# A transformer layer on one core: a short weight group with high and low parts side by side, chunk outputs copied a step earlier, and new orders between images

## The diff under test

In layer 1 the short second group has at most 64 columns in use. Its weights are stored as high (64) and low (64) columns side by side (W1T), so that each of the three row groups takes two matmuls in place of three. The two halves of the resulting rows are added afterwards: ScalarE copies the lower half (HTOP), VectorE adds the upper one (HSUM), ScalarE takes the relu and VectorE the low part, which lie on top of each other in one tile (H2T). Layer 2 takes H2T in one matmul, with the second weights stored twice. The short group is computed first, before the wide one.

In the heads' loop a chunk's value matmuls go from 3, 3 and 2 blocks in three steps to 2 in each of four steps, the first of them behind the transposes; the copy of the chunk's output goes to the step that ends it. The orders between images change for TensorE, ScalarE and VectorE.

```diff
@@ heads' loop, TensorE @@
-        if g >= 4 and g % 4 > 0:
+        if 4 <= g < STEPS and g % 4 > 0:
+            values(i, g // 4 - 1, 2 * (g % 4), 2 * (g % 4) + 2)
+        elif STEPS < g < STEPS + 4:
             values(i, g // 4 - 1, *((0, 3), (3, 6), (6, 8))[g % 4 - 1])
         if 0 <= g < STEPS:
             turn(i, g)
+            if g >= 4 and g % 4 == 0:
+                values(i, g // 4 - 1, 0, 2)
             if projection(g):
                 project(i, *projection(g))
@@ layers 1 and 2, TensorE @@
-            for m in range(2):
-                if q >= 1:
-                    wait("b_h2lo", i, 2 * (q - 1) + m + 1)
-                n = 0
-                for k in range(3):
-                    if m == 0:
-                        wait("b_h1lo", i, 3 * q + k + 1)
-                    K = P if k < 2 else 2 * TAIL + 2
-                    for w, hh in ((W1H, H1H), (W1L, H1H), (W1H, H1L)):
-                        mm = pe.matmul(pa[m][:, :], w[0:K, k, m * P:(m + 1) * P], hh[q % 2][0:K, k, :],
-                                       start=(n == 0), stop=(n == 8))
-                        n += 1
-                mm.then_inc(S["b_l1"], 1)
+            else:
+                wait("b_h2sum", i, q)
+            rows = [P, P, 2 * TAIL + 2]
+            for k, K in enumerate(rows):
+                wait("b_h1lo", i, 3 * q + k + 1)
+                w = W1T[0:K, k, :, :].rearrange("p a b -> p (a b)")
+                pe.matmul(pa[1][:, :], w, H1H[q % 2][0:K, k, :], start=(k == 0), stop=False)
+                mm = pe.matmul(pa[1][:, :], w, H1L[q % 2][0:K, k, :], start=False, stop=(k == 2))
+            mm.then_inc(S["b_l1"], 1)
+            if q >= 1:
+                wait("b_h2lo", i, 2 * q)
+            for k, K in enumerate(rows):
+                pe.matmul(pa[0][:, :], W1H[0:K, k, :], H1H[q % 2][0:K, k, :], start=(k == 0), stop=False)
+                pe.matmul(pa[0][:, :], W1L[0:K, k, :], H1H[q % 2][0:K, k, :], start=False, stop=False)
+                mm = pe.matmul(pa[0][:, :], W1H[0:K, k, :], H1L[q % 2][0:K, k, :], start=False, stop=(k == 2))
+            mm.then_inc(S["b_l1"], 1)
...
-            for m in range(2):
-                K = P if m == 0 else TAIL + 2
-                pe.matmul(py[:, :], W2S[0:K, m, :], H2H[0:K, m, :], start=(m == 0), stop=False)
-                mm = pe.matmul(py[:, :], W2S[0:K, m, :], H2L[0:K, m, :], start=False, stop=(m == 1))
-            mm.then_inc(S["b_l2"], 1)
+            pe.matmul(py[:, :], W2S[:, 1, :], H2T[:, :], start=True, stop=False)
+            pe.matmul(py[:, :], W2S[:, 0, :], H2H[:, :], start=False, stop=False)
+            pe.matmul(py[:, :], W2S[:, 0, :], H2L[:, :], start=False, stop=True).then_inc(S["b_l2"], 1)
@@ heads' loop, ScalarE and VectorE: the copy of a chunk @@
-        if g >= 8 and g % 4 == 0:
-            ck = g // 4 - 2
+        if g >= 7 and g % 4 == 3:
+            ck = g // 4 - 1
@@ layer 1, ScalarE @@
-            for m in range(2):
-                wait("b_l1", i, 2 * q + m + 1)
-                if q >= 1 and m == 0:
-                    wait("b_l2", i, q)
-                act.activation(M["H2H"][:, m, :], pa[m][:, :], ACT.Relu).then_inc(S["b_h2hi"], 1)
+            wait("b_l1", i, 2 * q + 1)
+            if q >= 1:
+                wait("b_h2sum", i, q)
+            act.activation(M["HTOP"][:, :], pa[1][D:P, :], ACT.Copy).then_inc(S["b_h2top"], 1)
+            wait("b_h2sum", i, q + 1)
+            if q >= 1:
+                wait("b_l2", i, q)
+            act.activation(M["H2T"][0:D, :], M["HSUM"][:, :], ACT.Relu).then_inc(S["b_h2hi"], 1)
+            wait("b_l1", i, 2 * q + 2)
+            act.activation(M["H2H"][:, :], pa[0][:, :], ACT.Relu).then_inc(S["b_h2hi"], 1)
@@ layer 1, VectorE @@
-            for m in range(2):
-                wait("b_h2hi", i, 2 * q + m + 1)
-                dve.scalar_tensor_tensor(out=M["H2L"][:, m, :], in0=pa[m][:, :], scalar=0.0,
-                                         in1=f32(M["H2H"][:, m, :]), op0=ALU.max, op1=ALU.subtract)\
-                   .then_inc(S["b_h2lo"], 1)
+            wait("b_h2top", i, q + 1)
+            if q >= 1:
+                wait("b_h2lo", i, 2 * q - 1)
+            dve.tensor_tensor(M["HSUM"][:, :], pa[1][0:D, :], M["HTOP"][:, :], ALU.add).then_inc(S["b_h2sum"], 1)
+            wait("b_h2hi", i, 2 * q + 1)
+            dve.scalar_tensor_tensor(out=M["H2T"][D:P, :], in0=M["HSUM"][:, :], scalar=0.0, in1=f32(M["H2T"][0:D, :]),
+                                     op0=ALU.max, op1=ALU.subtract).then_inc(S["b_h2lo"], 1)
+            wait("b_h2hi", i, 2 * q + 2)
+            dve.scalar_tensor_tensor(out=M["H2L"][:, :], in0=pa[0][:, :], scalar=0.0, in1=f32(M["H2H"][:, :]),
+                                     op0=ALU.max, op1=ALU.subtract).then_inc(S["b_h2lo"], 1)
@@ orders between images, the part of the network on TensorE @@
-        V2 B5 V3 B6 B7 V4 V5 F0 F1 V6 V7 L0 F2 F3 Q0 L1 L10 Q1 L2 L20 L11 L12 L21 L3 Q2 L22 L13 P0 L23 P1 Y0 Q3
+        V1 V2 V3 B6 V4 B7 V5 V6 F0 V7 F1 L0 F2 F3 Q0 L1 L10 L2 L11 L20 L3 Q1 L12 L21 Q2 L22 L13 P0 L23 P1 Y0 Q3
```

More of the change, by code:

```diff
@@ L48 @@
     "b_tok": 8, "b_copy": 8, "b_stat": 16, "b_var": 7, "b_std": 1, "b_sel": 1, "b_scale": 8, "b_feat": 1, "b_ft": 4,
-    "b_ftc": 4, "b_l0": 12, "b_h1hi": 12, "b_h1lo": 12, "b_l1": 8, "b_h2hi": 8, "b_h2lo": 8, "b_l2": 4, "b_yf": 4,
+    "b_ftc": 4, "b_l0": 12, "b_h1hi": 12, "b_h1lo": 12, "b_l1": 8, "b_h2top": 4, "b_h2sum": 4, "b_h2hi": 8, "b_h2lo": 8, "b_l2": 4, "b_yf": 4,
     "b_yt": 1, "b_add": 1, "b_back": 8, "b_out": 8, "b_store": 32,
@@ L83, in build @@
         W0 = sb("W0", [NF, 3, P], F32R)
-        W1H = sb("W1H", [P, 3, 2 * P], F32R)
-        W1L = sb("W1L", [P, 3, 2 * P], F32R)
+        W1H = sb("W1H", [P, 3, P], F32R)
+        W1L = sb("W1L", [P, 3, P], F32R)
+        W1T = sb("W1T", [P, 3, 2, D], F32R)
         W2S = sb("W2S", [P, 2, P], F32R)
@@ L110, in build @@
             "ident": ident, "b_qk": b_qk, "b_v": b_v, "bo_all": bo_all, "ramp": ramp, "iota": iota,
-            "W0": W0, "W1H": W1H, "W1L": W1L, "W2S": W2S,
+            "W0": W0, "W1H": W1H, "W1L": W1L, "W1T": W1T, "W2S": W2S,
         }
@@ L152, in build @@
                      (iota[:, :], iota_d), (w0r[:, :], w0), (w0m[:, :], w0mask), (w1r[:, :], w1),
-                     (w2r[:, :, :], w2)]
+                     (w2r[:, 0, :], w2[:, 0, :]), (w2r[0:D, 1, :], w2[0:D, 1, :]), (w2r[D:P, 1, :], w2[0:D, 1, :])]
             raw_q = raw[:, :].rearrange("p (a b) -> p a b", b=P)[:, :, 0:D]
+            w1m = w1r[:, :].rearrange("p (k m n) -> p k m n", k=3, m=2)
             with nc.Block() as block:
@@ L188, in _ @@
                     act.activation(w0h[:, :], w0r[:, :], ACT.Copy).then_inc(s_w_hi, 1)
-                    act.activation(W1H[:, :, :].rearrange("p a b -> p (a b)"), w1r[:, :], ACT.Copy)\
-                       .then_inc(s_w_hi, 1)
+                    act.activation(W1H[:, :, :], w1m[:, :, 0, :], ACT.Copy).then_inc(s_w_hi, 1)
+                    act.activation(W1T[:, :, 0, :], w1m[:, :, 1, 0:D], ACT.Copy).then_inc(s_w_hi, 1)
                     act.activation(W2S[:, :, 0:4], w2r[:, :, 0:4], ACT.Copy).then_inc(s_w_hi, 1)
@@ L206, in _ @@
                     dve.tensor_scalar(b_qk[0:D, :], b_qk[0:D, :], QSCALE, None, ALU.mult)
-                    dve.wait_ge(s_w_hi, 6)
+                    dve.wait_ge(s_w_hi, 7)
                     dve.tensor_tensor(w0l[:, :], w0r[:, :], f32(w0h[:, :]), ALU.subtract).then_inc(s_small, 1)
-                    dve.tensor_tensor(W1L[:, :, :].rearrange("p a b -> p (a b)"), w1r[:, :],
-                                      f32(W1H[:, :, :].rearrange("p a b -> p (a b)")), ALU.subtract)
+                    dve.tensor_tensor(W1L[:, :, :], w1m[:, :, 0, :], f32(W1H[:, :, :]), ALU.subtract)
+                    dve.tensor_tensor(W1T[:, :, 1, :], w1m[:, :, 1, 0:D], f32(W1T[:, :, 0, :]), ALU.subtract)
                     dve.tensor_tensor(W2S[:, :, 4:8], w2r[:, :, 0:4], f32(W2S[:, :, 0:4]), ALU.subtract)
@@ L228, in build @@
                                    (12 * KB, "H1L0", [P, 3, 512], F32R), (18 * KB, "H1L1", [P, 3, 512], F32R),
-                                   (24 * KB, "H2H", [P, 2, 512], F32R), (28 * KB, "H2L", [P, 2, 512], F32R),
+                                   (24 * KB, "H2H", [P, 512], F32R), (26 * KB, "H2L", [P, 512], F32R),
+                                   (28 * KB, "H2T", [P, 512], F32R),
+                                   (68 * KB, "HTOP", [D, 512], F32), (70 * KB, "HSUM", [D, 512], F32),
                                    (32 * KB, "X1", [P, CT, HW], F32), (48 * KB, "FT", [NF, 2 * HW], F32R),
@@ L275 @@
 EDGES = {
-    "tensor": """T0 T1 T2 E65 E66 E67 T3 T4 T5 T6 T7 O0 O1 O2 O3 O4 O5 O6 O7 U0 U1 B0 U2 B1 U3 B2 U4 B3 U5 U6 B4 U7 V0 V1
-        V2 B5 V3 B6 B7 V4 V5 F0 F1 V6 V7 L0 F2 F3 Q0 L1 L10 Q1 L2 L20 L11 L12 L21 L3 Q2 L22 L13 P0 L23 P1 Y0 Q3
+    "tensor": """T0 T1 E65 E66 E67 T2 T3 T4 T5 T6 T7 O0 O1 O2 O3 O4 O5 O6 O7 U0 U1 B0 B1 B2 U2 U3 B3 V0 U4 U5 B4 B5 U6 U7
```

(13 more changed lines are left out.)

## The computation

```python
xs = ln_c(x).reshape(N, 512, 1024).transpose(0, 2, 1)
q, k, v = xs @ Wq.T + bq, xs @ Wk.T + bk, xs @ Wv.T + bv     # 8 heads of 64
attn = softmax(q @ k.T / 8)                                  # per head, 1024 x 1024
x = x + (attn @ v @ Wo.T + bo)                               # reshapes left out
t = tokens(x); u = ln_t(t)
x_ge = features(u)               # 2 positions used, 5 of 160 entries filled
for i in range(3):               # two networks, add and sub, 160 wide
    h = h @ W[i].T + b[i]
    if i < 2: h = relu(h)
y = where(m_add, y_add, where(m_sub, y_sub, x_ge))           # entries 100, 101
out = u + one_hots(round(y)); x = t + out
```

## The kernel as it stood

| | before |
|---|---|
| median of 3 runs | 2641.2 us (2638.88 to 2643.03) |
| profiled execution, its own time | 2638.7 us |
| span in the profile | 2636.9 us |
| granted TensorE clock, mean | 0.989 |
| TensorE busy | 2510.1 us (95%), 13344 matmuls |
| VectorE, ScalarE, GpSimd busy | 1909.7 (72%), 1721.2 (65%), 890.0 us (34%) |
| chain that ended last | TensorE 79%, VectorE 11%, ScalarE 5% |

### One profiled run, no edit

One profiled execution on the slowest core, in us unless ns is written; L12 is line 12 of the kernel. 1 busy time (PEld: TensorE's weight loads), 2 busy tenths in 40 slices (PEclk: granted clock), 3 DMA queues, 4 the chain that ended last, 5 costly groups with the idle time before them and its releaser, 6 DMA issues.

```text
span 2636.9 us, 37209 instructions
## 1 busy us (share of the span) xinstructions
PE 2510.1 (95%) x13344; PEld 2053.7 (78%) x13344; DVE 1909.7 (72%) x3507; ACT 1721.2 (65%) x3048; POOL 890.0 (34%) x804
## 2 busy tenths in 40 slices
PE   4999999999999999999999999999999999999986
PEld 3788777887788777887778878788787887778874
DVE  4677767777677776778767786677867777677763
ACT  3677547775477755777367773677736776477753
POOL 0244403444144431444314433144422444134430
PEclk9999999999999999999999999999999999999997
DMA  6222313232033411234123331232412223123310
GB/s 253 62 73 63 140 33 87 70 111 102 17 92 84 128 65 48 80 77 132 49 65 77 76 124 45 76 75 67 151 33 69 76 69 140 33 81 76 83 50 32
DMA packets 79941, 215.14 MB, mean 82 GB/s; under 512 B 9968, under 2 KB 10256, under 8 KB 74000
## 3 DMA queue, kind: packets, MB, share of 16 engines
q1 hardware_dynamic: 79760, 212.77, 26.9%
HBM read 103.68 MB, written 25.17 MB: 49 GB/s over the span
## 4 chain that ended last, share of the span: by engine, by line
PE 79%; DVE 11%; ACT 5%; issue 2%; POOL 1%; DMA 1%; SPq 0%; ACTq 0%; DVEq 0%
PE pT L486 14%; PE pJ L452 10%; PE pO L501 9%; PE pO L502 9%; PE pS L473 7%; PE pS L474 7%; PE pa L549 5%; PE po L625 5%; PE pv L598 5%; PE pv L452 2%; DVE PL L834 2%; ACT PH L716 2%; ACT PR L685 1%; DVE b_stats L996 1%; DVE nmax L805 1%
## 5 line engine op out<-in xcount | busy, mean ns | idle before, releaser
L409 POOL TENSOR_SCALAR PR<-PR,rinv 128x1024 f32<-128x1024 f32 x512 | 575.3, 1124 | 1237.0 <-DVE rinv L809 1237.0
L834 DVE TENSOR_TENSOR PL<-pT,PH 128x512 fp32r<-128x512 f32 x1024 | 658.5, 684 | 326.4 <-ACT PH L716 324.5
L716 ACT ACTIVATE PH<-pT 128x512 fp32r<-128x512 f32 x1024 | 557.4, 598 | 359.9 <-PE pT L486 348.0
L805 DVE TENSOR_REDUCE nmax<-pS 128x1 f32<-128x1024 f32 x512 | 622.5, 1216 | 33.7 <-PE pS L474 25.6
L685 ACT ACTIVATE PR<-pS,nmax 128x1024 f32<-128x1024 f32 x512 | 574.7, 1123 | 4.7 <-DVE nmax L805 1.5
L486 PEld LDWEIGHTS pT<-ident,PR 128*128 128x128 f32 x4096 | 475.4, 141 | 99.8 <-POOL PR L409 37.5
L486 PE MATMUL pT<-ident,PR 128*128 128x128 f32 x4096 | 534.6, 273 | 12.7 <-POOL PR L409 10.6
L501 PE MATMUL pO<-PH,VS 128*128 128x512 f32 x1024 | 410.3, 401 | 14.6 <-DVE OT L825 14.6
L473 PE MATMUL pS<-KHL,QS 128*128 128x512 f32 x1024 | 415.7, 406 | 4.6 <-ACT PR L685 2.2
L502 PE MATMUL pO<-PL,VS 128*128 128x512 f32 x1024 | 406.8, 397 | 0.0
L474 PE MATMUL pS<-KHL,QS 128*128 128x512 f32 x1024 | 402.2, 393 | 0.0
(11 more groups left out here) (151 smaller groups left out, 3023.1 us busy)
## 6 DMA issues: line engine op xcount, KB each, us to landing
KHL<-HL SPq DMA_DIRECT2D x192, 256.0 KB, 3.6
X<-in_x SPq DMA_DIRECT2D x64, 512.0 KB, 6.9
WQ<-wqk_split SPq DMA_DIRECT2D x64, 512.0 KB, 4.3
QS<-HL SPq DMA_DIRECT2D x192, 128.0 KB, 3.0
WO<-wo_split SPq DMA_DIRECT2D x16, 1024.0 KB, 7.3
out<-X SPq DMA_DIRECT2D x16, 1024.0 KB, 4.3
KHL<-wv_split SPq DMA_DIRECT2D x14, 1024.0 KB, 8.9
KHL<-KHL SPq DMA_DIRECT2D x16, 512.0 KB, 4.2
```

The source lines that it names most:

```text
L409: pool.tensor_scalar(PR[g % 2][:, :], PR[g % 2][:, :], M["rinv"][:, g:g + 1], 1.0, ALU.mult, ALU.mult)\
L716: act.activation(PH[ck % 2][:, 4 * half:4 * half + 4, (g % 4) * P:(g % 4 + 1) * P], pT[half][:, :].rearrange("p (k n) -> p k n", k=4), ACT ...
L805: dve.tensor_reduce(nmax[:, g:g + 1], pS[g % 2][:, :], AX.X, ALU.max, negate=True).then_inc(S["a_max"], 1)
L834: dve.tensor_tensor(PL[ck % 2][:, ks, qs], pT[half][:, :].rearrange("p (k n) -> p k n", k=4), f32(PH[ck % 2][:, ks, qs]), ALU.subtract).th ...
```

## Timing with the edit

The edit saved 1.5% of the run time.

| | before | after |
|---|---|---|
| median | 2642.1 us (2638.9 to 2647.3, 4 runs) | 2603.1 us (2602.5 to 2604.4, 4 runs) |
| ratio, with its 95% interval | | 0.9851 (0.9834 to 0.9868) |
| profiled execution, its own time / span | 2638.7 / 2636.9 us | 2602.5 / 2600.4 us |
| TensorE busy, matmuls | 2510.1 us, 13344 | 2471.8 us, 13216 |
| TensorE idle (span less busy) | 126.8 us | 128.6 us |

What follows compares the result with a forecast made beforehand. TensorE's own stream was taken to bound the kernel, so the count and spacing of matmuls matter. From 2641.2 us, 31 for the removed matmuls and 9 for the chunk outputs were subtracted, orders at zero: 2601 us, range 2589 to 2617.

Steps and rivals of the forecast that it cites:

- The network's saving: Layers 1 and 2: fewer matmuls save 33 us over 4 chunks and 8 images, 31 us after losses at the end.
- What bounds the kernel: Network's layers and heads' loop: TensorE's stream is busy for whole windows; added activation and add fit ScalarE's and VectorE's idle half.
- The removed matmuls, 31 us: Layer 1 from 18 to 15 at 0.24 us each, layer 2 from four to three at 0.33: 1.05 us a chunk.
- The last image, 2 of 4 us lost: Layers of the final image: no next image fills gaps, so the longer relay loses 2 us of the 4 us saved.
- The chunk outputs, 9 us: Heads' loop: moving the copy to the chunk's last step regains 9 of 14.6 us TensorE waited for VectorE's combining.
- The new orders, zero: Engine lists between images: no matmuls changed, nor the chain at the end; zero, plus or minus 8 us.
- The way to the other side, 0.1 us a step: Heads' loop: fuller chunk-beginning step and ScalarE's wait lose 51 us over 512 steps, giving 2652 us; slower 0.04.

## Looking back

### Why the prediction was right in its total, and where its terms were off

The prediction was 2601 us in a range of 2589 to 2617; the change takes 2603.1 us. The main cause is that TensorE's stream, which bounds the kernel, lost 128 matmuls: with four overwritten matmuls added to each layer chunk, which brings the count back, the changed kernel took 2633.7 us, 30.6 us more, 0.239 us each. That is most of the 39 us gained. That the total came within 2 us is in part luck: two terms were off in opposite ways. The network's saving was put some 8 us too low, that of the chunk outputs 9 us too high.

**What bounds the kernel: right.** The prediction said that TensorE's stream is what counts, and that the work added to VectorE and ScalarE fits their idle time. Busy time of TensorE fell by 38.3 us and the span by 36.5, while its idle time stayed (126.8 and 128.6 us). In a window of the network's layers VectorE was busy for 82% of the time and TensorE still filled it.

**The removed matmuls, 31 us: the count right, the rows missed.** For the count alone, 30.6 us were measured. The prediction read 0.33 us for each of layer 2's four matmuls as their price. In truth a full-height matmul costs 0.24 us there too; the rest is a seam, paid when the stream goes from 128 rows to 34 and back. Before, four matmuls with such a seam took 1.21 us where four of 128 rows would take 0.94, and the step behind them 0.10 us more. The new layer 2 has only 128-row matmuls. With its first one cut to 34 rows, at the same count, the kernel took 2618.0 us, 15 us more. Of these some 10 us can be read off the trace between the images and at the end, as 0.39 us in three of an image's four chunks (in the fourth a wait takes it up); the rest lies in the heads' loops, at whose starts the granted clock fell more often. The padded kernel, which has the old count but no 34-row matmuls, stayed 7.4 us below the kernel before. How much of that is the old seams is not shown: its granted clock was higher too, 0.9906 against 0.9884 on average, worth some 6 us by an estimate (0.0022 of 2640 us), and its heads' loops were 7 us longer. The old kernel without its seams was not measured.

**The last image, 2 of 4 us lost: off.** From the last transposes of the heads' loop to the end the profiles show 104.1 us before and 96.8 after, a gain of 7.3 us. TensorE waits much in that stretch and its granted clock is 0.50, its lower level of 1.2 GHz, for some of it. Two lines of the timeline before show layer 1's matmuls there, 0.43 us apart in place of 0.23:

```profile
2611.81 0.63 PE L549 MATMUL pa<-H1H,W1H 128*128 128x512 f32 x1
2612.24 0.63 PE L549 MATMUL pa<-H1H,W1L 128*128 128x512 f32 x1
```

The relay did become longer, but of the 6.4 us that layer 2 waited over the kernel only 3.1 us lay in the last image, and there the wait grew to no more than 3.6 us (the longest from 1.4 to 2.2), while a matmul saved at the lower clock is worth more.

**The chunk outputs, 9 us: wrong.** The step that failed is "I count 9 us back". With the chunk outputs alone the kernel took 0.9998 of the time before (0.9990 to 1.0007), and without them the rest of the change took 0.9853, the same as with them (0.9851). The wait for VectorE's combining did vanish, all 14.6 us of it, and came back under another name: in the end of the loop and behind it the stream outruns the relay from transposes to low part, and TensorE now waits there for PL, the low part (15.5 and 6.2 us, against 1.5 before). The three kinds of waits there, combining, normalised rows and PL, add up to 26.7 us before and 26.5 after. The wait was a symptom of a short stream beside a relay, and its releaser was only the last in a row.

**The new orders, zero: right alone, wrong in company.** Put into the kernel before without anything else, they gave 0.9996 of its time. With the new network they are worth 8 to 11 us, at the edge of the 8 us that the prediction allowed them or past it: the whole change with the old orders took 0.9884 of the time before. The part that counts is the order of the layers: with it new and the rest of the lists old, the whole change took 0.9842. With the old order of the layers, the short group's longer relay of copy, add, relu and subtract holds TensorE up twice an image at layer 1's second chunk, 4.7 us in all, and each restart costs about 0.1 us more (the first matmul behind such a wait is followed after 0.33 us in place of 0.23; 14 of them, 1.4 us). The rest, about 5 us, goes by an estimate with the granted clock, 0.989 on average over the runs with the old orders and 0.991 with the new layers' order; 0.002 of 2600 us is 5 us. In the two traces the clock fell six times and three times between the first and the last heads' loop. No experiment held the clock fixed, so this share is not shown. Why the clock falls less often then was not settled: the one long wait of 2.3 us ahead of the output projection, behind which it fell in several images, is there in both kernels.

So the saving of the network with the new orders is not 31 us but some 39 (without the chunk outputs the change took 0.9853 of the time before), of which the old order of the layers would take some 10 back; and the 9 us of the chunk outputs were never there.

**The way to the other side, 0.1 us a step: did not happen.** The heads' loop became 0.8 us an image longer (212.6 to 213.4 us), 6.4 us in all, about 0.01 us a step, where the prediction's worst case had 51 us. The seven stretches between the loops became 5.0 us shorter each (106.2 to 101.2 us), 35 us in all; there, and in the 7.3 us at the end, lies the gain. With the old split of the value matmuls the time was the same (0.9856 of before).

### What to carry to other kernels

Where one engine's stream fills the time, price a change by the distance of starts in the timeline, and look at what stands at both ends of the group: a change of shape can be part of that distance. A wait in front of the bound engine is not a gain to be had until the second releaser behind it is known: add up all waits of the stretch, and ask which of them stays. A group that becomes cheaper on the bound engine by a longer relay on the others may need its consumers moved later in the list, as here, so judge the order together with the relay and not alone.

### What the runs showed of the hardware

In this kernel changing the rows of a matmul stream costs time at 34 and 32 rows and not at 66. From 66 rows to 34 the step between starts was 0.31 us, back to 128 rows 0.43 and once more 0.33, where 128 and 66 rows alternate at 0.23; behind the 32-row matmuls of layer 0 the steps in the trace before were 0.32 and 0.34 us. The Trainium skill's page TensorEngine Tiling (Array Packing), section Key Properties, says that changing the tiling mode drains TensorE, and its section Available Configurations lists modes of 64 and 32 rows beside the full 128. The trace fits that (66 rows free, 34 not) and puts a price on it, 0.37 to 0.39 us for a pair of changes. That the 34-row matmul runs in such a mode is shown by no row here.

A wait of some 2 us can be followed by a stretch at the lower clock, which costs more on top. In the whole change with all old orders the output projection's matmuls waited 2.26 us and then went on at the lower level of 1.2 GHz for a while. Its timeline has the wait:

```profile
630.83 1.71 PE L634 MATMUL po<-WO,OH 128*128 128x512 f32 x4 [2.26 <-DVE X L989]
```

and its windows behind it the clock (the last three columns are granted clock, DMA share and GB/s):

```profile
630.00:632.00 2.00, 1.17 (x4) 0.97 (x5) 1.28 (x3) 0.00 (x0) 2.00 (x2) 0.81 0.00 0
632.00:634.00 2.00, 2.00 (x6) 1.57 (x5) 0.00 (x0) 0.00 (x0) 2.00 (x3) 0.50 0.00 0
634.00:636.00 2.00, 2.00 (x9) 1.64 (x8) 0.55 (x1) 0.00 (x0) 2.00 (x2) 0.84 0.00 0
```

The shares lost, 0.19 + 0.50 + 0.16 of 2 us each, make 1.7 us. In the traces of all kernels here, every such fall between the first heads' loop and the end of the last stands behind one of two places: this wait (1.8 to 2.4 us), or two waits of about 1 us each at the start of an image's heads' loop. It does not happen behind every one of them: in this trace it fell behind five of the seven waits of this kind between the images. So the number of these stretches can differ from one execution to the next; most of the spread of 5 to 10 us between executions of one kernel goes along with the mean granted clock (2612 us at 0.991, 2619 to 2621 us at 0.988 to 0.989 with the network alone).
